# Stage one of a two-layer graph kernel from a feature-major copy of x

## What was changed

x comes in two copies. One is `x_t`, eight blocks of 128 features by 512 nodes; the other is x in eight blocks of four tiles, each contiguous in memory, as is the store of the second layer's input (`h1_d`). TensorE multiplies `x_t` by `cmat`, the identity less 1/128, which subtracts each node's mean; the relu and the product with `w0tu` follow, and 1/std is multiplied in as the result leaves PSUM. The statistics come in three batches, the products use three pairs of banks, and the small weights are loaded by the ScalarE queue. The masks start after the seventh group of x.

```diff
-    FIRST = 3
+    EDGES = (0, 2, 5, NG)
...
-    h1_d = nc.dram_tensor("h1_d", (P, T, F), F32).ap()
+    h1_d = nc.dram_tensor("h1_d", (NG // 2, P, 2 * Q, F), F32).ap()
...
+        xts = h2[:, :, :, :].rearrange("p t s f -> p (t s f)").bitcast(F32)
...
-            return bank[2 + 2 * (q % 2) + k][:, 0:2 * (F + 3)].rearrange("p (t f) -> p t f", f=F + 3)
+            return bank[2 + 2 * (q % 3) + k][:, 0:2 * (F + 3)].rearrange("p (t f) -> p t f", f=F + 3)
...
-            sp.dma_start(xs[:, 0:Q, :], x[:, 0:Q, :]).then_inc(x_in[0], 16)
-            sp.dma_start(w0_s[:, :], w0).then_inc(w0_in, 16)
-            sp.dma_start(w0tu[:, 0:F], w0_t).then_inc(w0_in, 16)
-            sp.dma_start(att_s[:, 0:1], att_src.rearrange("a f -> f a")).then_inc(w0_in, 16)
-            sp.dma_start(att_s[:, 1:2], att_dst.rearrange("a f -> f a")).then_inc(w0_in, 16)
-            for q in range(1, NG):
-                rows = slice(q * Q, (q + 1) * Q)
-                sp.dma_start(xs[:, rows, :], x[:, rows, :]).then_inc(x_in[q], 16)
+            for q in range(NG):
+                sp.dma_start(xts[:, q * CW:(q + 1) * CW], x_t[q]).then_inc(xt_in[q], 16)
+                sp.dma_start(xs[:, q * Q:(q + 1) * Q, :], x[q]).then_inc(x_in[q], 16)
...
-            pool.wait_ge(x_in[NG - 1], 16)
+            pool.wait_ge(x_in[NG - 2], 16)
...
-            def norm(q):
-                act.wait_ge(norm_ready, 1 if q < FIRST else 2)
-                if q >= 2:
-                    act.wait_ge(turned, q - 1)
-                for k in range(2):
-                    t = q * Q + k
-                    act.activation(h0[:, q % 2, k, :], xs[:, t, :], ACT.Identity, bias=shift[:, t:t + 1],
-                                   scale=rstd[:, t:t + 1]).then_inc(h0_act, 1)
...
             def keep(q):
                 act.wait_ge(h_done, q + 1)
-                act.activation(hx[:, q * Q + 2:q * Q + 4, :], projected(q, 1), ACT.Copy).then_inc(kept_act, 1)
+                act.wait_ge(rstd_ready, batch_of(q) + 1)
+                for k in range(2):
+                    t = q * Q + 2 + k
+                    act.activation(hx[:, t, :], projected(q, 1)[:, k, :], ACT.Copy, scale=rstd[:, t:t + 1])\
+                        .then_inc(kept_act, 1)
+
+            act.dma_start(w0_s[:, :], w0).then_inc(w0_in, 16)
+            act.dma_start(att_s[:, 0:1], att_src.rearrange("a f -> f a")).then_inc(w0_in, 16)
+            act.dma_start(att_s[:, 1:2], att_dst.rearrange("a f -> f a")).then_inc(w0_in, 16)
+            act.dma_start(w0tu[:, 0:F], w0_t).then_inc(w0_in, 16)
...
             def keep(q):
                 v.wait_ge(h_done, q + 1)
-                v.tensor_copy(hx[:, q * Q:q * Q + 2, :], projected(q, 0)).then_inc(kept, 1)
+                v.wait_ge(rstd_ready, batch_of(q) + 1)
+                rows = slice(q * Q, q * Q + 2)
+                v.tensor_tensor(hx[:, rows, :], projected(q, 0),
+                                rstd[:, rows].unsqueeze(2).to_broadcast([P, 2, F + 3]), ALU.mult).then_inc(kept, 1)
...
+            v.tensor_scalar(cmat[:, :], ident[:, :], 1.0 / F, None, ALU.subtract).then_inc(center_ready, 1)
...
-            def turn(q):
-                pe.wait_ge(h0_act, 2 * (q + 1))
-                pe.wait_ge(h0_dve, 2 * (q + 1))
+            def center(q):
+                pe.wait_ge(xt_in[q], 16)
                 if q >= 2:
                     pe.wait_ge(h0t_ready, q - 1)
-                for k in range(Q):
-                    last = pe.transpose(bank[q % 2][:, k * P:(k + 1) * P], h0[:, q % 2, k, :], ident[:, :])
-                last.then_inc(turned, 1)
+                pe.matmul(bank[q % 2], cmat[:, :], xts[:, q * CW:(q + 1) * CW], start=True, stop=True).then_inc(centered, 1)
...
-            pe.matmul(bank[6][:, 0:2], w0_s[:, :], att_s[:, :], start=True, stop=True).then_inc(u_done, 1)
-            unread(20, bank[7], w0_s)
-            pe.wait_ge(id_ready, 2)
-            turn(0)
+            pe.matmul(bank[2][:, 0:2], w0_s[:, :], att_s[:, :], start=True, stop=True).then_inc(u_done, 1)
+            center(1)
             pe.wait_ge(u_ready, 1)
-            for q in range(1, NG):
-                if q == FIRST:
-                    unread(14, bank[7], ident)
-                turn(q)
-                products(q - 1)
+            for q in range(2, NG):
+                products(q - 2)
+                center(q)
+            products(NG - 2)
             products(NG - 1)
```

More of the change, by code:

```diff
@@ L38, in __call__, with graph_layers @@
         self.settle(0)
-def graph_layers(nc, x, adj_b, w0, w0_t, att_src, att_dst, gat_w, gat_w_t, gat_a,
+def graph_layers(nc, x, x_t, adj_b, w0, w0_t, att_src, att_dst, gat_w, gat_w_t, gat_a,
                  e_wih_t, e_whh_t, e_bih, e_bhh, n_wih_t, n_whh_t, n_bih, n_bhh, out):
     P = 128
-    T, F = x.shape[1:]
+    NG, _, Q, F = x.shape
+    T = NG * Q
     N = T * P
     H = gat_w.shape[0]
-    Q = 4
-    NG = T // Q
     CW = Q * P
@@ L128, in graph_layers @@
                 xs = sb("xs", [P, T, F], F32, a_scope)
-                h0 = sb("h0", [P, 2, Q, F], F32, a_scope)
+                cmat = sb("cmat", [P, P], F32, a_scope)
                 h0t = sb("h0t", [P, 2, CW], F32, a_scope)
@@ L209, in graph_layers @@
         x_in = [sem(f"a_x_in{q}") for q in range(NG)]
+        xt_in = [sem(f"a_xt_in{q}") for q in range(NG)]
         w0_in, weights_in = sem("a_w0_in"), sem("a_weights_in")
@@ L214, in graph_layers @@
         counted, var_ready, root_ready = sem("a_counted"), sem("a_var_ready"), sem("a_root_ready")
-        norm_ready, turned = sem("a_norm_ready"), sem("a_turned")
-        h0_act, h0_dve, r_wide = sem("a_h0_act"), sem("a_h0_dve"), sem("a_r_wide")
+        rstd_ready, centered = sem("a_rstd_ready"), sem("a_centered")
+        center_ready, r_wide = sem("a_center_ready"), sem("a_r_wide")
         h0t_ready, h_done, kept, kept_act = sem("a_h0t_ready"), sem("a_h_done"), sem("a_kept"), sem("a_kept_act")
@@ L257, in projected, with batch_of @@
         def projected(q, k):
-            return bank[2 + 2 * (q % 2) + k][:, 0:2 * (F + 3)].rearrange("p (t f) -> p t f", f=F + 3)
+            return bank[2 + 2 * (q % 3) + k][:, 0:2 * (F + 3)].rearrange("p (t f) -> p t f", f=F + 3)
         def batch(b):
-            return slice(0, FIRST * Q) if b == 0 else slice(FIRST * Q, T)
+            return slice(EDGES[b] * Q, EDGES[b + 1] * Q)
+        def batch_of(q):
+            return sum(q >= e for e in EDGES[1:])
         def piece(b):
@@ L286, in _, with rows8 @@
         def _(sp):
-            sp.dma_start(xs[:, 0:Q, :], x[:, 0:Q, :]).then_inc(x_in[0], 16)
-            sp.dma_start(w0_s[:, :], w0).then_inc(w0_in, 16)
-            sp.dma_start(w0tu[:, 0:F], w0_t).then_inc(w0_in, 16)
-            sp.dma_start(att_s[:, 0:1], att_src.rearrange("a f -> f a")).then_inc(w0_in, 16)
-            sp.dma_start(att_s[:, 1:2], att_dst.rearrange("a f -> f a")).then_inc(w0_in, 16)
-            for q in range(1, NG):
-                rows = slice(q * Q, (q + 1) * Q)
-                sp.dma_start(xs[:, rows, :], x[:, rows, :]).then_inc(x_in[q], 16)
+            def rows8(c):
+                sp.dma_start(xg[:, :, :].rearrange("p (g k) f -> p g (k f)", g=2),
+                             x[2 * c:2 * c + 2].rearrange("g p k f -> p g (k f)")).then_inc(xg_in, 16)
+            for q in range(NG):
+                sp.dma_start(xts[:, q * CW:(q + 1) * CW], x_t[q]).then_inc(xt_in[q], 16)
+                sp.dma_start(xs[:, q * Q:(q + 1) * Q, :], x[q]).then_inc(x_in[q], 16)
             sp.dma_start(gwt[:, :, :], gat_w_t.rearrange("h g f -> g h f")).then_inc(weights_in, 16)
@@ L297, in _ @@
                 sp.dma_start(ga[:, :], gat_a[:, 0:F, 0].rearrange("h f -> f h")).then_inc(weights_in, 16)
-            sp.dma_start(xg[:, :, :], x[:, tiles8(0), :]).then_inc(xg_in, 16)
+            rows8(0)
             def factors(c):
@@ L329, in _ @@
                     sp.wait_ge(h1_dve, Q)
-                sp.dma_start(h1_d[:, tiles8(c), :], h1_of[c]).then_inc(h1_stored, 16)
+                sp.dma_start(h1_d[c], h1_of[c]).then_inc(h1_stored, 16)
                 if c == 0:
@@ L333, in _ @@
                 if c + 1 < C1:
-                    sp.dma_start(xg[:, :, :], x[:, tiles8(c + 1), :]).then_inc(xg_in, 16)
+                    rows8(c + 1)
             for k, weight in enumerate((e_wih_t, e_whh_t)):
@@ L353, in _ @@
                 rows = slice(k * Q2, (k + 1) * Q2)
-                sp.dma_start(h1f[:, rows, :], h1_d[:, rows, :]).then_inc(h1_in[k], 16)
+                sp.dma_start(h1f[:, rows, :], h1_d[k]).then_inc(h1_in[k], 16)
             sp.wait_ge(y_ready, 1)
@@ L410, in root @@
                 act.activation(std[:, rows], var[:, rows], ACT.Sqrt, scale=0.25).then_inc(root_ready, 1)
-            def norm(q):
-                act.wait_ge(norm_ready, 1 if q < FIRST else 2)
-                if q >= 2:
-                    act.wait_ge(turned, q - 1)
-                for k in range(2):
-                    t = q * Q + k
```

(114 more changed lines are left out.)

1 line of the change is left out of this document (removed).

## The program it belongs to

```python
h = jnp.maximum(_layernorm(x, axis=-1), 0.0)         # x: 4096 x 128, no gain and no bias
x = x + _L0_gnn_ref(h, adj, W, attn_src, attn_dst)   # the first graph layer
h = jnp.maximum(_layernorm(x, axis=-1), 0.0)
x = x + _L1_gnn_ref(h, adj, adj, ...)                # three heads, two GRU cells
...
def _L0_gnn_ref(x, adj, W, attn_src, attn_dst):
    h = x @ W.T
    a_src = (h * attn_src).sum(axis=-1)
    a_dst = (h * attn_dst).sum(axis=-1)
    scores = a_src[None, :] + a_dst[:, None]
    mask = (adj > 0).astype(h.dtype)
    s = jnp.where(scores > 0, scores, ALPHA * scores) * mask
    s = s - jnp.max(s, axis=1, keepdims=True)
    e = jnp.exp(s) * mask
    w = e / (jnp.sum(e, axis=1, keepdims=True) + 1e-08)
    return jax.nn.elu(w @ h)
```

## Where the time went without the edit

| | us |
|---|---|
| median of 3 runs | 401.88 (400.29 to 424.68) |
| the profiled execution | 402.04 |
| its span on the slowest core | 399.8 |
| TensorE products busy | 370.3 (93%) |
| VectorE busy | 309.2 (77%) |
| ScalarE busy | 285.9 (71%) |
| mean granted TensorE clock, core 3 | 0.982 |

### Its profile

How to read it: one execution, slowest core, us unless ns; L and a number is a source line. 1 busy time by engine, 2 the same in 40 slices (tenths; PEclk the granted TensorE clock), 3 DMA queues, 4 the chain that set the end, 5 groups by cost and what they waited for, 6 DMA issues and landing times.

```text
span 399.8 us, 8628 instructions; the slowest of 8 cores (396.5 to 399.8 us)
## 1 busy us (share of the span) xinstructions
PE 370.3 (93%) x3649; PEld 337.0 (84%) x3649; DVE 309.2 (77%) x523; ACT 285.9 (71%) x376; POOL 42.5 (11%) x51
## 2 busy tenths in 40 slices
PE   4799999999999999999799999999896999988981
PEld 4798999999999999999799999997454678866840
DVE  1957776777998867899977899774827999899915
ACT  1487767666788976887786878973613899898941
POOL 1510100101101010104002000005000000050000
PEclk9999999999999999999999999999989899998998
DMA  6899999999999999999999992052988000000000
GB/s 118 198 67 84 104 132 82 83 85 84 86 85 108 79 116 105 81 85 100 97 113 111 79 94 25 2 107 65 348 161 213 3 0 3 0 2 2 2 2 26
DMA packets 24630, 33.35 MB, mean 83 GB/s; under 512 B 3952, under 2 KB 13712, under 8 KB 24592
## 3 DMA queue, kind: packets, MB, share of 16 engines
q0 software_dynamic: 12864, 20.97, 58.5%
q1 hardware_dynamic: 11728, 11.83, 12.5%
HBM read 76.29 MB, written 2.38 MB: 197 GB/s over the span
## 4 chain that ended last, share of the span: by engine, by line
PE 77%; DVE 10%; ACT 5%; issue 4%; DMA 2%; SPq 1%; DVEq 0%
PE banks L1048 56%; PE banks L1166 5%; PE banks L1081 3%; ACT mask L560 2%; PE banks L968 2%; DMA xs<-in_x 2%; DVE w L777 2%; PE banks L1029 2%; DVE mask L869 1%; PE banks L1068 1%; PE banks L975 1%; PE banks L958 1%; DVE full L863 1%; PE banks L1016 1%; ACT mask L553 1%
## 5 line engine op out<-in xcount | busy, mean ns | idle before, releaser
L1048 PE MATMUL banks<-hx,w 128*128 128x129 f32 x2048 | 231.2, 275 | 2.6 <-DVE w L777 2.4
L1048 PEld LDWEIGHTS banks<-hx,w 128*128 128x128 f32 x2048 | 229.6, 192 | 3.1 <-DVE w L777 2.7
L777 DVE SCALAR_TENSOR_TENSOR w<-rel,scal,mask 128x1024 f32<-128x1024 f32 x127 | 166.7, 1318 | 38.0 <-PE banks L1048 34.6
L515 ACT ACTIVATE rel<-rrow,scal 128x1024 f32<-128x1024 f32 x96 | 117.4, 1235 | 31.1 <-DVE w L777 31.0
L560 ACT ACTIVATE mask<-mask,kb 128x512 int16<-128x512 bf16 x84 | 53.8, 709 | 3.4 <-DVE mask L879 3.3
L1166 PEld LDWEIGHTS banks<-mask 128*128 128x128 bf16 x768 | 46.9, 100 | 10.3 <-issue 5.2
L1166 PE MATMUL banks<-mask 128*128 128x129 f16 x768 | 50.9, 224 | 3.9 <-ACT mask L560 3.6
L515 ACT ACTIVATE rel<-banks,scal 128x1024 f32<-128x1024 f32 x31 | 37.2, 1203 | 14.7 <-DVE w L777 14.7
L365 POOL DMA_DIRECT2D mask<-in_adj_b x32 | 23.0, 725 | 161.6 <-DMA mask<-in_adj_b 143.6
L879 DVE TENSOR_TENSOR mask<-m,est 128x2048 bf16<-128x2048 bf16 x24 | 30.3, 1262 | 0.0
L869 DVE TENSOR_TENSOR mask<-full,mask 128x512 f16<-128x512 f32 x24 | 17.7, 736 | 3.7 <-ACT mask L553 3.5
(11 more groups left out here) (211 smaller groups left out, 273.3 us busy)
## 6 DMA issues: line engine op xcount, KB each, us to landing
mask<-in_adj_b POOLq DMA_DIRECT2D x32, 512.0 KB, 55.5
m<-mask POOLq DMA_DIRECT2D x4, 1024.0 KB, 10.1
xs<-in_x SPq DMA_DIRECT2D x8, 256.0 KB, 7.9
xg<-in_x SPq DMA_DIRECT2D x4, 512.0 KB, 12.9
mask<-h_d SPq DMA_DIRECT2D x4, 512.0 KB, 8.1
rrow<-r_d SPq DMA_DIRECT2D x3, 512.0 KB, 11.8
h_d<-h SPq DMA_DIRECT2D x3, 512.0 KB, 11.2
h_d<-rel SPq DMA_DIRECT2D x1, 512.0 KB, 6.5
```

The costliest lines, as they stand in the source:

```text
L515: act.activation(rel[:, k % 2, :], rrow[:, c % 2, :] if c else wide, ACT.Relu, bias=nes[:, j:j + 1], scale=es2[:, j:j + 1]).then_inc(rel_d ...
L777: v.scalar_tensor_tensor(w[:, k % SLW, :], rel[:, k % 2, :], es[:, j:j + 1], mask[:, c, j, :], ALU.add, ALU.mult).then_inc(w_done, 1)
L1048: last = pe.matmul(acc[c % 2][it // PER][:, at:at + F1], w[:, k % SLW, it * P:(it + 1) * P], hx[:, j, 0:F1], start=j == 0 and it % PER == ...
```

## Expected

The feed was to bind stage one: last x block near 22.3 us, statistics to scaled copies until 26.7, plus an unchanged 6.5: loop at 33.2, 4.1 earlier. Net gain 3.6 to 5 us; 397.2 us predicted, range 392.5 to 401.5.

## Timing with the edit

New time over old: 0.9918, so faster.

| | before | after |
|---|---|---|
| median, timed beside each other | 402.34 us (6 runs, from 400.29) | 398.46 us (6 runs, 397.70 to 399.54) |
| ratio after to before | | 0.9918, 95% interval 0.9892 to 0.9944 |
| span of the slowest core, profiled | 399.8 us (core 3) | 396.8 us (core 0) |
| mean span of the eight cores | 398.3 us | 394.25 us |

The kernel is 0.8% faster, about 3.3 us by the ratio. One run of before at 424.68 us was disturbed and is left out of the ratio.

What follows compares the result with a forecast made beforehand.

Steps and rivals of the forecast that it cites:

- The stage's sum: Stage one: last x block near 22.3 us, scaled copies done at 26.7, masked loop starting at about 33.2.
- The forecast's 5 and 15 us: Stage one on TensorE: eight groups at 1.9 us make 15 us, from about 5 us on, done by 21 if fed.
- the feed binds: Stage one loads: x_t adds 2.1 MB, 7.4 us at 282 GB/s, so the last x block lands near 22.3 us.
- a lead of 4.1 us at the loop's start: Start of the masked loop: about 33.2 us instead of 37.3, with the 6.5 us after the last copy unchanged.
- gate only the scaled copies: End of stage one: TensorE needs only x_t; statistics hold up only the scaled copies, which take 1.3 us.
- Later loads hold: Mask loads after the first: 32 landed by about 241 us, 7.1 us each, while the loop used one per 7.4.
- The total: Whole kernel: net gain 3.6 to 5 us, carried one for one to the end; 397.2 us predicted.

## Review

### Why the prediction was right, and which of its steps missed

The forecast was 397.2 us with 392.5 to 401.5, a small gain and most likely within 2%. It took 398.46 us, ratio 0.9918 (0.9892 to 0.9944), and the gain was 3.3 us where 3.6 to 5 had been named.

**Main cause of the outcome.** Before, TensorE could not turn and multiply a group before its batch's 1/std was there: the first turn came at 14.1 us, mean of the cores, the tiles of the second batch were normalised only at 19.5 to 21.6, and the last product ended at 29.5. In the changed kernel TensorE's work needs no 1/std. It starts in earnest when the small weights land, at 9.5 us, and ends at 24.7, although centring and products take TensorE 15.3 us where turns and products took 12.3. The first w of the masked loop comes 4.5 us sooner, mean of the cores. With only the block layout put into the kernel before, it took 401.53 us, ratio 0.9987: the layout is at most a small part of the gain. With the wait for the statistics put back into the changed kernel ahead of each centring product, all its other savings kept, the loop began 12 us later and it took 411.59 us. About 4 of these 12 us are a lower granted clock, and a part is the order of work that the wait brought; the other 8 are more than the change won. That the dependency carries the gain is shown; how many us it alone is worth isn't. The new kernel also has fewer products whose results nobody reads (12 in the stage, 34 before). No run took these alone away, but the traces before bound them: ahead of the second batch they held TensorE up by at most 0.5 us in the mean.

**The stage's sum was right, by errors that offset each other.** The forecast said that a group costs TensorE 1.9 us; it took 1.75. It said that TensorE could start at about 5 us; after the first centring product it could not go on before 9.5 (8.4 on core 0), since the weights land late: the turned weight took 6.3 us from its issue on core 0, where it had taken 2.3 as a load of the kernel before (core 3), and was issued on a queue of its own. (The forecast's 5 and 15 us are 20, and not 21; nothing rests on that.) The weight now stands beside the blocks of x_t and x instead of behind one block of x. The Trainium skill, DMA: Bandwidth & Descriptors, Issuing engines are not separate DMA queues, says that loads of all issuers run on the same 16 engines and interleave; the trace agrees, in that the queue of its own didn't bring the weights sooner. The blocks of x alone were enough for it: with x_t not loaded at all, it still took 7.9 us on core 6. And the forecast said that the feed binds, with the last block near 22.3 us, 7.4 us later than before; it landed at 19.9, mean of the cores, 5.6 us later, since the feed moved 309 GB/s from 12 to 16 us and not 282. The feed bound only the tail: with x_t not loaded at all, the last block landed 6.8 us sooner and the first w came just 1.1 us sooner. Forecast was a lead of 4.1 us at the loop's start, measured 4.5.

**A step that failed in the stage: the statistics "gate only the scaled copies".** At the end they gated TensorE too. The relu copies of the last two groups stand on ScalarE behind the third batch's root, and on seven cores the products of the seventh group began 0.4 to 1.1 us after the last centring. So the tail from the last block's landing to the last copy was longer than forecast, 5.5 us in the mean (19.9 to 25.4) for 4.4, and took back a part of what the faster feed gave.

**The step that failed in the loop: "Later loads hold".** The forecast set the mean interval of all 32 mask loads (7.1 us) against the loop's use (7.4 us; the traces show 7.2) and concluded that only the first mask would be tight. The first was indeed nearly in time: three cores waited 1.5 to 1.7 us for it, where half a microsecond had been forecast. But the intervals are uneven: 6 to 7 us for most, and one of about 10 us between 42 and 54 us, when the 10 us by which the masks used to be ahead was gone. VectorE waited for masks on every core, 4.6 to 11.6 us, 8.5 on average. Most of that cost nothing, as VectorE has 0.5 us to spare per step. It cost the loop 1.0 us: from the first w to step 56 it took 104.90 us, against 103.95 before, and 103.91 when the first column block used only the masks of the first load. That 1 us is most of what lies between the 4.5 us won in the stage and the measured gain. The 10 us interval follows the load of a score row (4 KB written to all 128 partitions, 512 KB): with one such load made 47 us later, a second interval of 9.2 to 10.6 us appeared behind it on every core.

**The total.** At step 56 the lead was 3.5 us, and the gain over all runs 3.3, just under the 3.6 to 5 us that the forecast named. Its point, 397.2 us, lies 4.7 us under the 401.88 it started from, more than its own lead of 4.1 us at the loop's start: that it is only 1.3 us off is in part luck. The mean span of the eight cores fell by more, 4.05 us, in the profiled executions; most of the difference is a fall of the granted clock in the loop, worth 2 us, which hit one core after and three before. The slowest span fell by 3.0: that one core is the slowest after, and the slowest before was not among the three.

### What to carry to other kernels

Find what the busiest engine's first work waits for, and see whether algebra can move that wait to the place where the result leaves PSUM: a scale per row commutes with relu and product, so only the mean has to come first, and a product takes that off without any statistics. Then ask what had slack before: a start 4.5 us sooner and a load 3.8 us later take 8 us from the slack of every buffer in between. Check each landing against its use, and not the mean interval. Then count what the consumer's own idle time absorbs before pricing such a wait.

### What the runs showed of the hardware

**A clock drop in the middle of a busy loop, on some cores only.** Near 190 us TensorE waits once for w in every core, 1.0 to 2.2 us after and 1.5 to 2.2 before. The w it waits for took VectorE 5.7 us on core 0 after instead of 1.3, while GpSimd multiplied mask blocks; on the eight cores after, one w took 2.5 to 5.7 us there. The two ran side by side each time, and no run separates them. Core 0 after:

```profile
184.98 5.65 DVE L783 SCALAR_TENSOR_TENSOR w<-rel,scal,mask 128x1024 f32<-128x1024 f32 x1 [0.50 <-PE banks L1052]
185.57 3.97 POOL L389 TENSOR_TENSOR mask<-mask,off 128x1024 fp8e4<-128x1024 fp8e4 x2
```

On some cores the granted clock then falls to the lower of its two levels, 1.2 GHz. Windows of core 0 after:

```profile
188.00:190.00 2.00, 0.45 (x5) 0.26 (x3) 2.00 (x1) 0.00 (x0) 1.54 (x1) 1.00 1.00 86
190.00:192.00 2.00, 1.31 (x7) 1.31 (x8) 1.86 (x7) 1.33 (x2) 0.00 (x0) 0.74 1.06 96
192.00:194.00 2.00, 2.00 (x11) 2.00 (x11) 1.99 (x2) 1.85 (x4) 0.00 (x0) 0.50 1.07 79
```

Step 56 to step 88 took 63.9 us there and 61.1 to 62.2 on the other seven. Before, three cores (2, 4 and 5) had it in the profiled execution, also with 63.9 us against 61.8 to 62.2. In these two traces it hit the cores that had waited longest, 2.2 us; but without x_t one core waited 2.3 us at full clock, and another that had waited 2.0 fell. It hits other cores in other traces. Where it hits the core that ends last, about 2 us are added, over half of what this change won.

**The same bytes in blocks of 256 KB moved faster.** From 6 to 9 us core 3 moved 78 GB/s with the old layout and 261 with blocks, with nothing else changed in the stage: the kernel before with this layout alone. With the old layout four cores moved 78 to 100 GB/s in that window, with blocks none moved less than 186. Over the whole of x it is less: the last block landed 0.5 us sooner, mean of the cores. The spread of the cores at the loop's start fell with it, from 3.0 us (33.45 to 36.45) to 0.4 (33.92 to 34.33).
